# A query softmax in two parts with a running maximum, and other times for the copies of Wq and Wk

### What does this kernel compute?

```python
def ffn(x):                                  # 64 channels, 16 inner units each
    s = x @ Win + bin_
    h = relu(s[..., None] * W1 + b1)
    return (einsum('btmh,mh->btm', h, W2) + b2) @ Wout + bout

def attn(x):                                 # D = 1024, H = 16, dh = 64, S = 4096
    mixed_q, mixed_k = x @ Wq + bq, x @ Wk + bk
    q_w = softmax((mixed_q @ Wqa + bqa) * scale, axis=1)         # over the tokens
    pooled_q = einsum('bsh,bshd->bhd', q_w, heads(mixed_q))
    mixed_qk = mixed_k * pooled_q
    k_w = softmax((mixed_qk @ Wka + bka) * scale, axis=1)
    pooled_k = einsum('bsh,bshd->bhd', k_w, heads(mixed_qk))
    return (pooled_k * mixed_q) @ Wt + bt + mixed_q

x = x + 0.5 * ffn(layernorm(x))
x = x + attn(layernorm(x))
x = x + 0.5 * ffn(layernorm(x))
```

### What does the change do?

- Start: Wq^T is loaded in two halves, behind the small tables; VectorE sums five of its eight chunks, ScalarE three. Two memsets go from VectorE to GpSimd.
- Query softmax: the blocks of the first 5 tiles (QT) get their maximum, exponentials and weights, and a part of their pooling products, within the last steps of the phase before. The other 12 blocks follow in phase B. The first part is then scaled by exp(maximum of the first part less running maximum) and added.
- The turn of the feed-forward values to token-major uses 32 transposes into two banks and two copies, in place of four banks and four copies.
- The copies of Wq and Wk are stored behind tile 4 of phase A instead of tile 6. The fetch of Wk starts one step later in phase C, with half of Wq; the other half of Wq is fetched at the start of the second phase B.

```diff
...
+QT = 5
...
-        return i if si == 0 else 4 + i
+        return (2 if si == 0 else 6) + i
+
+    early_bank = ((6, 7), (5, 4))
+    q_blocks = (slice(0, 4 * QT), slice(4 * QT, NB))
+    softmax_steps = ("max0", "ref0", "copy0", "max1", "run1", "ref1", "fd1", "dn1", "gs1",
+                     "wg1", "pa1", "pb1", "rd1", "max2", "ref2", "rd2")
+
+    def at(si, name):
+        return len(softmax_steps) * si + softmax_steps.index(name) + 1
...
-        e.dma_start(out=wqf_s, in_=wqT_l).then_inc(S["ld_wqf"], 16)
         e.dma_start(out=eyef_s[:], in_=eye_l).then_inc(S["ld_eye"], 16)
         e.dma_start(out=inner_s[:], in_=inner_l).then_inc(S["ld_set"], 16)
         e.dma_start(out=pairs_s[:], in_=pairs_l).then_inc(S["ld_set"], 16)
+        e.dma_start(out=wqf_s[:, 0:4], in_=wqT_l[:, 0:4]).then_inc(S["ld_wqf0"], 16)
+        e.dma_start(out=chan_s[:], in_=chan_l).then_inc(S["ld_set"], 16)
+        e.dma_start(out=hb_s[:], in_=hb_l).then_inc(S["ld_set"], 16)
+        e.dma_start(out=wka_s[:], in_=wka_l).then_inc(S["ld_set"], 16)
+        e.dma_start(out=wqf_s[:, 4:NCH], in_=wqT_l[:, 4:NCH]).then_inc(S["ld_wqf1"], 16)
...
-            if t == NT - 2 and nseq > 1:
+            if t == 4 and nseq > 1:
                 park("ld_wq", wqb_d, r2_s)
                 park("ld_wk", wkb_d, m_s[:, :, 0:D])
...
             if si > 0:
+                for s in range(4):
+                    e.wait_ge(S["d_ob%d" % s], 16 * ob_by[si - 1][s])
+                fetch("ld_r2b", wqb_d[4:NCH], r2_s[:, 4:NCH])
                 fetch("ld_r1b", wkTb_d, r1_s[:, :, 0:D])
-                for s in range(2, 4):
-                    e.wait_ge(S["d_ob%d" % s], 16 * 2 * NT * si)
-                fetch("ld_r2b", wqb_d, r2_s)
                 e.wait_ge(S["d_wtb"], 16)
...
-                    if b == 0 and joined(si) and k == NT:
+                    if b == 0 and joined(si) and k == NT + 1:
                         e.wait_ge(S["p_mm"], 8 * NT * (si + 1))
+                        fetch("ld_r2b", wqb_d[0:4], r2_s[:, 0:4])
                         fetch("ld_wkb", wkb_d, m_s[:, :, 0:D])
...
-        xn_load(0, 0, 0, 4)
         e.dma_start(out=wqab_s[:], in_=wqa_l).then_inc(S["ld_small"], 16)
         e.dma_start(out=wa_s[:, :, FM:NY], in_=woutT_l).then_inc(S["ld_small"], 16)
+        xn_load(0, 0, 0, 4)
         for n in others[1::2]:
             e.sem_clear(S[n])
         e.sem_inc(go, 1)
         e.wait_ge(go, 2)
-        for t in range(1, NT):
+        for t in range(1, 3):
+            xn_load(0, t, 0, 4)
+        e.memset(gte_s[64:128, :], 0.0).then_inc(S["g_one"], 1)
+        e.memset(mg_s[64:128, :], 0.0)
+        e.wait_ge(S["g_one"], 1)
+        e.memset(gte_s[64:65, :], 1.0).then_inc(S["g_one"], 1)
+        for t in range(3, NT):
...
+                if k == NT:
+                    e.wait_ge(S["s_sT"], in_no["a", 0, NT - 1])
+                    turned_max(0, 0, pb[early_bank[0][0]])
...
+                if k == NT + 2:
+                    e.wait_ge(S["s_g"], g_no["a", 0, NT - 1])
+                    early_weighted(0, (0, 1, 2))
...
+                if k == NT:
+                    spread_max(0, 0, pb[early_bank[0][0]][:, 128:128 + H])
...
-            for i in range(4):
-                for b in range(8):
-                    mm = e.matmul(pb[gt_bank(si, i)][:, b * FM:(b + 1) * FM],
-                                  gte_s[0:FM, blk(8 * i + b)], eyeb_s[0:FM, 0:FM], start=True,
-                                  stop=True)
+            for i in range(2):
+                out = pb[gt_bank(si, i)].bitcast(BF16)
+                for b in range(16):
+                    mm = e.transpose(out[:, b * FM:(b + 1) * FM], gte_s[0:FM, blk(16 * i + b)],
+                                     eyeb_s[0:FM, 0:FM])
                 mm.then_inc(S["p_gt"], 1)
...
-        def pooled(si, side):
-            n = 2 * si + side
-            e.wait_ge(S["s_gt"], 4 * (si + 1))
-            e.wait_ge(S["v_pm"], n + 1)
-            e.matmul(pb[4][0:H, 0:128], pm_s[:], eyef_s[:], start=True, stop=True).then_inc(
+        def turned_max(si, stage, bank):
+            e.wait_ge(S["v_pm"], 3 * si + stage + 1)
+            e.matmul(bank[0:H, 0:128], pm_s[:], eyef_s[:], start=True, stop=True).then_inc(
                 S["p_tp"], 1)
-            e.wait_ge(S["v_nd"], n + 1)
+
+        def spread_max(si, stage, out):
+            e.wait_ge(S["v_nd"], 3 * si + stage + 1)
+            e.matmul(out, onesf_s[0:H, :], nd_s[:], start=True, stop=True).then_inc(
+                S["p_bc"], 1)
+
+        def weighted(si, cs, part, bank, last=False):
+            n0, n1 = q_blocks[part].start, q_blocks[part].stop
+            for c in cs:
+                for nb in range(n0, n1):
+                    mm = e.matmul(bank[:, c * H:(c + 1) * H], xn(si, nb)[:, blk(c)],
+                                  er_s[:, nb, :], start=(c == 0 and nb == n0),
+                                  stop=(last and c == NCH - 1 and nb == n1 - 1),
+                                  skip_group_check=True)
+            return mm
+
+        def weighted_values(si, part, out):
+            n0, n1 = q_blocks[part].start, q_blocks[part].stop
+            for nb in range(n0, n1):
+                rows = 128 if nb < NB - 1 else 66
+                mm = e.matmul(out[0:rows, :], gflat_s[:, nb * 66:nb * 66 + rows],
+                              er_s[:, nb, :], start=(nb == n0), stop=(nb == n1 - 1),
+                              skip_group_check=True)
+            mm.then_inc(S["p_gs"], 1)
+
+        def early_weighted(si, cs):
+            e.wait_ge(S["v_er"], 3 * si + 1)
+            mm = weighted(si, cs, 0, pb[early_bank[si][1]], True)
+            if NCH - 1 in cs:
+                mm.then_inc(S["p_pool"], 1)
+
+        def pooled_query(si):
+            e.wait_ge(S["s_gt"], 2 * (si + 1))
             e.wait_ge(S["s_rr"], NT * (si + 1))
-            e.matmul(pb[5][:, 0:H], onesf_s[0:H, :], nd_s[:], start=True, stop=True).then_inc(
-                S["p_bc"], 1)
-            e.wait_ge(S["v_er"], n + 1)
+            turned_max(si, 1, pb[0])
+            early_weighted(si, (3, 4))
+            spread_max(si, 1, pb[1][:, 0:H])
+            early_weighted(si, (5, 6, 7))
             e.wait_ge(S["v_gone"], si + 1)
+            weighted_values(si, 0, pb[early_bank[si][0]][:, 256:256 + H])
+            e.wait_ge(S["v_er"], 3 * si + 2)
+            weighted_values(si, 1, pb[3][:, 0:H])
+            weighted(si, range(0, 4), 1, pb[2])
+            e.wait_ge(S["v_dn"], 2 * si + 1)
+            e.matmul(pb[1][:, H:2 * H], onesf_s[:], dn_s[:], start=True,
+                     stop=True).then_inc(S["p_dn"], 1)
+            weighted(si, range(4, NCH), 1, pb[2])
+            e.wait_ge(S["v_mx"], at(si, "wg1"))
+            e.wait_ge(S["ld_tail"], 16 * (si + 1))
+            for c in range(NCH):
+                mm = e.matmul(pb[2][:, c * H:(c + 1) * H], tail_s[:, blk(c)], wgk_s[:],
+                              start=False, stop=(c == NCH - 1), skip_group_check=True)
+            mm.then_inc(S["p_pool"], 1)
...
+                    if joined(si) and (k, b) == (NT, 2):
+                        e.wait_ge(S["v_ext"], 10 * NT * (si + 1))
+                        turned_max(si + 1, 0, pb[early_bank[si + 1][0]])
+                    if joined(si) and (k, b) == (NT, 3):
+                        spread_max(si + 1, 0, pb[early_bank[si + 1][0]][:, 128:128 + H])
+                    if joined(si) and (k, b) == (NT + 1, 3):
+                        early_weighted(si + 1, (0, 1))
+                    if joined(si) and (k, b) == (NT + 2, 2):
+                        early_weighted(si + 1, (2,))
...
-        e.memset(gte_s[64:128, :], 0.0)
-        e.memset(mg_s[64:128, :], 0.0)
...
+        e.wait_ge(S["ld_wqf0"], 16)
+        e.tensor_reduce(out=wmean_s[:, 0, 0:4], in_=wqf_s[:, 0:4, :], axis=AX.X,
+                        op=ALU.add).then_inc(S["v_wm"], 1)
+        e.wait_ge(S["ld_wqf1"], 16)
+        e.tensor_reduce(out=wmean_s[:, 0, 4:5], in_=wqf_s[:, 4:5, :], axis=AX.X,
+                        op=ALU.add).then_inc(S["v_wm"], 1)
+
...
+        def early_max(si):
+            bs = q_blocks[0]
+            e.wait_ge(S["v_sc"], NT * si + QT)
+            e.tensor_reduce(out=pm_s[:], in_=scores_h[:, :, bs], axis=AX.X,
+                            op=ALU.max).then_inc(S["v_pm"], 1)
+
+        def early_reference(si):
+            reference(si, 0, pb[early_bank[si][0]], 0)
+
+        def early_less(si):
+            maxima = pb[early_bank[si][0]][:, 128:128 + H]
+            less_max(si, 0, q_blocks[0], maxima)
+            e.tensor_copy(out=f_s[:], in_=maxima).then_inc(S["v_mx"], 1)
+
+        def early_weights(si):
+            e.wait_ge(S["s_exp"], 4 * si + 1)
+            e.wait_ge(S["s_sqa"], 4 * NT * (si + 1))
+            e.wait_ge(S["s_sqc"], 4 * NT * si)
+            weights_of(q_blocks[0])
+            e.tensor_reduce(out=rd_s[:], in_=scores_h[:, :, q_blocks[0]], axis=AX.X,
+                            op=ALU.add).then_inc(S["v_gy"], 1)
```

(173 more changed lines are left out.)

56 lines of the change are left out of this document (25 added, 31 removed).

### Where does the old version spend its time?

One profiled execution on the slowest core, in us unless ns is written; L12 is line 12 of the kernel. 1 busy time (PEld: TensorE's weight loads), 2 busy tenths in 40 slices (PEclk: granted clock), 3 DMA queues, 4 the chain that ended last, 5 costly groups with the idle time before them and its releaser, 6 DMA issues.

```text
span 796.3 us, 18036 instructions; the slowest of 8 cores (789.8 to 796.3 us)
## 1 busy us (share of the span) xinstructions
PE 631.9 (79%) x6542; PEld 376.0 (47%) x6542; DVE 450.7 (57%) x1179; ACT 279.7 (35%) x559; POOL 35.8 (4%) x57
## 2 busy tenths in 40 slices
PE   1367767557599999999999964566899999999974
PEld 1355555446345555444545431466355555555531
DVE  4264667504312456777778776422423568777876
ACT  0873894300021255454544534200111233323320
POOL 1100100000000100010000000100000000000000
PEclk9989898555599999999999976555799999999986
DMA  8999994997663954865785774853000002232225
GB/s 235 123 177 205 167 175 79 121 291 144 136 88 128 162 92 120 188 141 140 180 178 119 183 201 166 221 191 111 1 1 1 7 35 105 95 113 113 98 115 212
DMA packets 43656, 106.65 MB, mean 134 GB/s; under 512 B 5356, under 2 KB 9708, under 8 KB 41904
## 3 DMA queue, kind: packets, MB, share of 16 engines
q0 software_dynamic: 16688, 38.71, 32.2%
q1 hardware_dynamic: 26880, 66.77, 24.4%
HBM read 96.47 MB, written 46.40 MB: 179 GB/s over the span
## 4 chain that ended last, share of the span: by engine, by line
PE 63%; DVE 15%; issue 10%; DMA 5%; ACT 4%; DVEq 1%; SPq 0%; ACTq 0%; POOL 0%; POOLq 0%
PE psum L866 25%; PE psum L831 6%; PE psum L720 4%; PE psum L869 3%; PE psum L606 3%; PE psum L597 3%; PE psum L879 3%; PE psum L888 3%; DVE r_s L1416 2%; DMA r_s<-wqT_l 2%; DVE hbuf_s L1057 2%; DMA xy_d<-xy_s 2%; PE psum L749 2%; PE psum L809 1%; PE psum L587 1%
## 5 line engine op out<-in xcount | busy, mean ns | idle before, releaser
L866 PE MATMUL psum<-m_s,xT_s 128*128 128x512 bf16 x960 | 251.4, 378 | 3.3 <-DVE r_s L1416 3.1
L1479 ACT ACTIVATE junk_s<-xN_s 128x1024 bf16<-128x1024 bf16 x120 | 126.8, 1057 | 156.6 <-DVE xN_s L1335 150.0
L866 PEld LDWEIGHTS psum<-m_s,xT_s 128*128 128x128 bf16 x960 | 91.5, 97 | 111.8 <-issue 4.9
L1335 DVE SCALAR_TENSOR_TENSOR xN_s<-psum,stat_r,xN_s 128x512 bf16<-128x512 f32 x112 | 83.6, 749 | 83.4 <-PE psum L879 83.0
L869 PE MATMUL psum<-m_s,xT_s 128*128 128x130 bf16 x480 | 105.9, 221 | 0.0
L1057 DVE TENSOR_SCALAR hbuf_s<-sT_s,pairs_s,nb_s 128x512 bf16<-128x512 bf16 (+1 forms) x200 | 76.5, 445 | 1.2 <-ACT sT_s L1495 0.8
L1416 DVE TENSOR_TENSOR r_s<-psum,xN_s 128x512 f32<-128x512 f32 x112 | 71.1, 682 | 6.2 <-PE psum L888 5.5
L597 PE MATMUL psum<-hbuf_s,w2d_s 128*64 128x256 bf16 (+1 forms) x400 | 48.3, 335 | 11.9 <-DVE hbuf_s L1057 11.2
L831 PE MATMUL psum<-r_s 128*128 128x512 bf16 (+1 forms) x320 | 51.6, 322 | 0.1
L869 PEld LDWEIGHTS psum<-m_s,xT_s 128*128 128x128 bf16 x480 | 46.3, 97 | 7.1
L879 PE MATMUL psum<-mg_s,gte_s 128*128 128x512 bf16 x128 | 48.3, 378 | 0.0
(11 more groups left out here) (209 smaller groups left out, 785.6 us busy)
## 6 DMA issues: line engine op xcount, KB each, us to landing
out<-r_s SPq DMA_DIRECT2D x64, 512.0 KB, 2.9
xN_s<-xN POOLq DMA_DIRECT2D x8, 1024.0 KB, 23.1
xT_s<-xT POOLq DMA_DIRECT2D x8, 1024.0 KB, 11.4
xN_s<-xN POOLq DMA_DIRECT2D x16, 512.0 KB, 7.4
r_s<-wqT_l SPq DMA_DIRECT2D x1, 4096.0 KB, 18.6
r_s<-wqc_d SPq DMA_DIRECT2D x2, 2048.0 KB, 15.6
wqc_d<-m_s SPq DMA_DIRECT2D x1, 2048.0 KB, 25.2
r_s<-wtT_l POOLq DMA_DIRECT2D x1, 2048.0 KB, 21.7
```

Source lines behind the costliest of these rows:

```text
L866: e.matmul(out[:], x[:, c, blk(b)], m_s[:, c, half(v)], start=(c == 0), stop=False)
L1335: e.scalar_tensor_tensor(out=x, in0=banks[:, v, :], scalar=stats["r1"][:, nb:nb + 1], in1=x, op0=ALU.mult, op1=ALU.add).then_inc(S["v_x2"], 1)
L1479: e.activation(out=junk_s[:], in_=x, func=AF.Square, bias=0.0, scale=1.0, accum_out=stats[key][:, nb:nb + 1]).then_inc(S[name], 1)
```

### How long did it take before?

| | |
|---|---|
| time, median of 3 runs | 802.96 us (800.07 to 804.88) |
| profiled execution, time | 797.82 us |
| its span on the slowest core | 796.3 us |
| spans of the eight cores | 789.8 to 796.3 us |
| granted TensorE clock, mean of that core | 0.867 |
| busy: PE, DVE, ACT, POOL | 79%, 57%, 35%, 4% |
| chain that ended last, by engine | PE 63%, DVE 15%, issue 10%, DMA 5%, ACT 4% |
| query pooling, first sequence: maximum (L1189) starts, pooled result (L1231) ends | 149.44 us, 167.09 us |
| the same, second sequence | 506.35 us, 524.19 us |
| granted clock in 152:180 and in 506:525 us | 0.50 |

### What was expected?

Where the change acts, at the start and in the pooling after the query softmax, latency was taken to bind; DMA and vector work in between. 803 - 2.5 (start) - 9.5 (softmax), fetch 0, gave 791 us, range 781 to 800.

### Did it help?

The kernel needs nearly the same time, 0.36% more.

The changed kernel took 805.84 us (median of 19 runs, 803.31 us the fastest) against 802.96 us for the kernel before (19 runs, 799.56 us the fastest). The ratio is 1.0036, with a 95% interval of 1.0019 to 1.0054: a little slower, where 12 us less had been forecast. In a few runs the cores of one die show a lower granted clock and the time is up to a tenth longer; the medians here count these runs, and the ratios leave them out.

The account below looks back on a forecast made before the run.

Parts of the forecast that it names:

- 2.5 us at the start: Start: with three chunks left to ScalarE the transposes' copy starts at about 28.5 us; worth 4 us, 2.5 after DMA.
- 4.5 to 5 us net per sequence: Query softmax: 6 us saved by products done ahead, less some 1.5 us of early VectorE work; 9.5 us for two sequences.
- with fewer outputs behind it: Weight fetch one step later: 3 MB instead of 2 MB but fewer outputs behind; counted 0, several microseconds uncertain either way.
- strongest way to a slower kernel: Larger, later fetch holds last outputs 10 us longer, projection waits 5 us more, start's gain lost: 807 us; slower 0.07.
- 6 us of saving: Pooling after the query softmax: products, maximum, subtraction, exponential and weighting leave the path, merge adds about 1 us; perhaps 8.
- 1.5 us of early work in the tail: Tail before the query softmax: the early work costs some 1.5 us of VectorE per sequence.
- the first tokens land at 27.7 us: Start: the landing of the first tokens, from which the copy of transposes was to start at about 28.5 us.

### Why was the prediction wrong?

The forecast was 791 us, from 2.5 us at the start, 9.5 us in the query softmax of the two sequences, and nothing either way for the later fetch. The time was 805.84 us against 802.96 us, 1.0036 (1.0019 to 1.0054).

**The main cause is that the 12 us counted for the softmax and the start did not come.** With the fetches and the stores of the weight copies both put back as they were, so that only the softmax in two parts, the turn by transposes and the start are changed, the kernel took 809.56 us, 1.0055 (1.0025 to 1.0085): some 4 us more in place of 12 us less. Even the fastest kernel that was run, the changed one with the fetch of Wk put back one step, gained 2.8 us (0.9965), less than the 4 to 5 us that the earlier stores of the copies were worth. The steps that failed are "4.5 to 5 us net per sequence" and the 2.5 us of the start. The second cause is the later fetch, counted as 0: it cost 3 to 6 us, and without its part for Wk the changed kernel was faster than the kernel before. The earlier stores, counted nowhere, hid part of both.

- **The later fetch was counted as 0, and made the difference between a little slower and a little faster.** The step that failed: "with fewer outputs behind it", one step later would be about even. The output wait was read from the chain as 9.49 us, but VectorE idled for it only 2.3 us in that core, and not at all in six others. Now Wk is issued 27.5 us later, and with half of Wq, 3 MB in all, ahead of the stores of the last outputs of the first sequence; a store then takes 14.99 us, and VectorE idles 7.2 us in the mean, with the second phase B waiting behind. The time from the last product to the last output grew by 7.3 us, 40.4 to 47.7. With the fetch of Wk alone put back one step, and all the rest as changed, the kernel took 800.88 us, 0.9965 of the kernel before, where the changed one stands at 1.0036: 0.7%, about 5.7 us. With all the fetches put back it took 804.04 us, 0.9994, which is 0.4% less, as then a wait for Wq took its place; the fetches alone on the kernel before made it 1.0055. The forecast's own strongest way to a slower kernel named this hold, as one of 10 us, and gave it too little weight; the longer wait for Wq that it named beside it did not come in the changed kernel.
- **The gain of the softmax was mis-sized in the second sequence, and its condition missed.** The forecast counted 6 us of saving there (its terms add up to 5.6) and 1.5 us of early work in the tail. From the last output to the projection with Wq the changed kernel takes 20.2 us in place of 24.7: 4.5 us. The early work costs at most 1.9 us (40.4 to 42.3 us from the last product to the last output, with Wk's fetch put back; up to 0.9 us of it is a longer wait for output stores), and 1.2 us more go between the projection and the fold, for which no cause was tried. That leaves 1.4 us. And the 4.5 us exist only with half of Wq fetched early: with the old fetches TensorE waits 4.0 to 6.1 us for Wq, and the stage takes 24.1 us.
- **In the first sequence almost nothing was gained, where 4.5 to 5 us were forecast.** I took TensorE as idle during the last steps of the phase before. It takes its matmuls in program order: 60 early products and a stall, 5.72 us in the slowest core, stand between the last correction and the row that the second maximum, that of the last 12 blocks, needs. The maximum's matmul comes 10.5 us after the last correction in place of 6.1 us. Behind the maximum's matmul 3.7 us are saved (16.6 to 12.9 us until the projection with Wq), of the 6 us forecast. The earlier dates and the longer tail before them cancel: from the last transpose to the first matmul with Wk^T 53.7 us pass, where it was 54.0. With all early products moved behind the maximum it comes after 6.4 us, but the kernel took 807.80 us, 1.0051 (1.0024 to 1.0079): no gain. In its profiled execution the second sequence lost what the first gained there.
- **The start gained nothing, where 2.5 us were counted.** The step "the first tokens land at 27.7 us" took the old landing for a load that was issued later: they landed at 31.8 us (28.9 to 31.8 us over the eight cores, where the kernel before has 25.7 to 27.8 us), and the first transposes came 3.3 us later in the mean. From the last transpose on (118.9 us before, 118.8 us after, means of eight cores) nothing is left of either. The start alone gave 1.0020 (0.9986 to 1.0054), so a small loss is possible and a gain of 0.3% is not.
- **A gain that was not counted at all.** The copies of Wq and Wk, stored behind tile 4, use a stretch where the DMA engines were about half idle (share 0.45 in 120 to 140 us before, 1.06 after). With them put back behind tile 6 the kernel took 811.39 us, 1.0091 (1.0060 to 1.0122). This covers much of the loss. Between the first matmul with Wk^T and the first matmul of the fold, TensorE's stalls of over 1 us, in which it waits for nothing that the profile shows, then sum to 9.8 us in place of 6.4 (means of eight cores); but the kernel before also stored them behind tile 6, and has 6.3 us there. So the stores hurt only together with the new softmax, turn or start, and why is not shown.

What stays open: how the 4 us that softmax, turn and start cost together split among them (the start's own interval is 0.7% wide, and neither the softmax nor the turn was run alone), why TensorE's stalls grow, and what lengthens the tail of phase A by 1.2 us; the early VectorE work of the softmax stands in it, but was not taken out alone.

### What carries over to other kernels?

A long fetch put into a queue of stores costs by what stands behind it: read the idle time of the engine that waits for those stores, not the length of the store in the chain, and ask what is behind it in the new place. A shorter stage moves the date of every operand that the next one needs, so list their landings before counting its gain. Before work is moved "into idle time" of an engine that runs in program order, ask which instructions that others wait for come behind it there, and what moves with them: a low busy share does not answer it. Here neither place of the early products paid.

### What did the runs show of the hardware?

```profile
163.47 3.00 PE psum L720 x106
166.47 0.23 PE psum L725 x8
...
167.23 0.46 PE psum L741 x12
167.69 2.60 issue
```

- Their length varies, and the DMA share alone does not set it. In the changed kernel the one of 5.72 us fell where the share was 1.05 and one of 2.36 us where it was 0.44; in the kernel before, the one of 2.24 us fell at 1.06. The sum in the chain from 144 to 180 us is 8.8 us (mean of eight cores) against 7.1 us before, which takes back part of the gain; why is not shown.
- A DMA's place in a queue matters beside its size: with the fetch of Wk one step earlier a store behind its 2 MB took 9.88 us, and stores cost VectorE 1.3 us in the mean, though 1 MB of Wq still stood at the later place; with all 3 MB there it was 7.2 us. The bytes in all were the same. What 2 MB at the later place would cost was not run.
